# A two-layer attention and expert kernel: first modulation alone at the front, stacks loaded in groups, maxima moved inside SBUF, fewer filling products, new step order

**Trace summary.** The page is one execution under the profiler, slowest core; times in us unless marked ns, Lnnn a source line. Parts: engine busy times, 40 slices in busy tenths (PEclk is TensorE's granted clock), DMA queues, the critical chain, the costliest instruction groups (busy, mean ns, idle before and its releaser), DMA issues.

```text
span 716.6 us, 13429 instructions
## 1 busy us (share of the span) xinstructions
PE 680.3 (95%) x4759; PEld 356.4 (50%) x4759; DVE 459.4 (64%) x1079; ACT 351.5 (49%) x673; POOL 289.5 (40%) x323
## 2 busy tenths in 40 slices
PE   4989999999999869999989999999999999999996
PEld 2444322433543343334444445776676566676553
DVE  1548776765778869885445445866578765476553
ACT  0422667356245435546575652877364363843221
POOL 3431232122433322334441546155685534454553
PEclk9999999999999979999977999999999999999999
DMA  5378220412100432100400405122465720122210
GB/s 123 92 151 196 67 68 3 86 51 63 45 15 1 66 71 63 30 16 22 74 17 16 118 31 91 45 84 75 119 142 120 156 72 16 48 74 55 65 45 15
DMA packets 32250, 48.44 MB, mean 68 GB/s; under 512 B 5409, under 2 KB 19749, under 8 KB 30601
## 3 DMA queue, kind: packets, MB, share of 16 engines
q1 hardware_dynamic: 32184, 47.59, 28.7%
HBM read 39.60 MB, written 7.87 MB: 66 GB/s over the span
## 4 chain that ended last, share of the span: by engine, by line
PE 56%; DMA 1%; DVE 1%; SPq 1%; issue 1%; ACT 1%; POOL 1%; POOLq 0%; ACTq 0%; DVEq 0%
PE y_ps L1334 14%; PE room L1181 9%; PE room L1183 7%; PE room L1182 7%; PE side L1271 4%; PE room L1255 2%; PE side L1278 2%; PE room L1285 2%; PE room L1173 1%; DMA ks<-k_dram 1%; PE room L1230 1%; PE room L1233 1%; PE room L1296 1%; PE room L1206 1%; PE room L1309 1%
## 5 line engine op out<-in xcount | busy, mean ns | idle before, releaser
L840 POOL TENSOR_TENSOR hid_w<-hid,cw_all 128x512 f32<-128x512 f32 x128 | 165.0, 1290 | 171.8 <-DVE hid L1136 123.6
L1049 DVE TENSOR_REDUCE M<-room 128x1 f32<-128x384 f32 (+1 forms) x256 | 147.8, 618 | 47.9 <-PE room L1233 46.8
L932 ACT ACTIVATE probs<-room 128x512 f32<-128x512 f32 (+1 forms) x256 | 127.3, 545 | 68.3 <-PE room L1255 67.7
L957 ACT ACTIVATE silu<-room 128x512 f32<-128x512 f32 x136 | 81.4, 598 | 158.8 <-PE room L1183 149.9
L1181 PE MATMUL room<-h_hi,w_hi 128*128 128x512 f32 x272 | 155.5, 572 | 2.6 <-issue 1.6
L1127 DVE SCALAR_TENSOR_TENSOR silu<-silu,room 128x512 f32<-128x512 f32 x136 | 93.2, 686 | 100.1 <-ACT silu L957 99.0
L1334 PE MATMUL y_ps<-hid_w,w_dn 128*128 128x512 f32 x272 | 142.1, 605 | 1.6 <-POOL hid_w L840 1.2
L1136 DVE TENSOR_TENSOR hid<-silu,room 128x512 f32<-128x512 f32 x128 | 87.8, 686 | 32.6 <-PE room L1183 29.0
L1183 PE MATMUL room<-h_hi,w_lo 128*128 128x512 f32 x272 | 108.6, 399 | 0.0
L1182 PE MATMUL room<-h_lo,w_hi 128*128 128x512 f32 x272 | 108.4, 398 | 0.0
L813 POOL TENSOR_SCALAR_AFFINE_SELECT probs<-probs 128x512 f32<-128x512 f32 x64 | 40.7, 636 | 121.8 <-ACT probs L932 121.7
(11 more groups left out here) (136 smaller groups left out, 686.2 us busy)
## 6 DMA issues: line engine op xcount, KB each, us to landing
cw_all<-cw_dram SPq DMA_DIRECT2D x64, 256.0 KB, 3.6
w_raw<-wexp SPq DMA_DIRECT2D x17, 256.0 KB, 3.2
qs<-q_dram SPq DMA_DIRECT2D x32, 128.0 KB
q_dram<-q_parts SPq DMA_DIRECT2D x16, 192.0 KB, 3.6
k_dram<-k_parts SPq DMA_DIRECT2D x16, 192.0 KB, 2.8
ks<-k_dram SPq DMA_DIRECT2D x16, 192.0 KB
w_dn<-wexp SPq DMA_DIRECT2D x17, 128.0 KB, 2.8
qs<-q_dram SPq DMA_DIRECT2D x32, 64.0 KB
```

Source lines behind the costliest of these rows:

```text
L840: pool.tensor_tensor(hid_w[:, unit(j, n) % HOLD, :], hid[:, n % 2, :], cw_all[:, i % RING, :], ALU.mult).then_inc(f_hw, 1)
L932: act.activation(prob[:, i % 2, n % 4, lo:hi], into[:, lo:hi], ACT.Exp, scale=SCALE).then_inc(taking("scores", n, j), 1)
L957: act.activation(silu[:, n % 2, :], home("g", n, j)[:], ACT.Tanh, scale=0.5).then_inc(f_th, 1)
L1049: dve.reduce_max(M[:, t, pair, half:half + 1], into[:, lo:hi], AX.X).then_inc(taking("max", n, j), 1)
```

**Starting point.**

| what | value |
|---|---|
| median of 3 runs | 723.3 us (722.42 to 723.96) |
| profiled execution | 718.35 us, of it a span of 716.6 us |
| TensorE products, busy | 680.3 us (95%) |
| VectorE, busy | 459.4 us (64%) |
| ScalarE, busy | 351.5 us (49%) |
| GpSimd, busy | 289.5 us (40%) |
| filling products | 271, begun between 16.3 and 156.3 us; 71.9 us busy |
| mean granted TensorE clock | 0.98 of full |
| DMA | 48.44 MB; 28.7% of 16 engines' span on the main queue |

**Computes.**

```python
x = hidden_states                                    # (4, 512, 128)
for l in (0, 1):
    mod = (silu(c[l]) @ wmod[l]).reshape(4, 6, 1, 128)
    sa, ca, ga, sb, cb, gb = (mod[:, i] for i in range(6))
    ga = (2 * (ga >= 0) - 1) * maximum(abs(ga), 0.25)      # gb alike
    h = layernorm(x) * (1 + ca) + sa
    x = x + ga * attention[l](h)      # l = 0: band of +-256 keys; l = 1: windows of 64, step 32
    h = layernorm(x) * (1 + cb) + sb
    x = x + gb * experts[l](h)        # top 2 of 8, silu(g) * u; l = 0 also has a shared expert
```

**Modification.** The modulation of the first layer's attention has a step of its own ("mod"), from a load of two of the twelve blocks of modulation weights; the other ten blocks are loaded by a step behind the first key store and multiplied in "mod_rest", and the gates follow. The remaining weights and the later sequences are loaded by steps as well. Five small loads are issued by ScalarE's queue. The ones in the key stacks are written by memsets of the whole stack. A stack is loaded by transfers of 16 partitions each, for the first job in two groups of four head pairs. The rows of maxima go from SBUF to SBUF in six transfers and no longer through DRAM. Filling products take 60% of a gap under 2 us, or the gap less 0.8 us. The priorities of the steps (SOONER) are new, and the two memsets between the layers are a scheduled step.

```diff
+LATER = [(0, 1), (1, 0), (1, 1)]
+LOADS = [2, 1, 1, 1, 1, 1, 1, 1]
...
-    mT=("ACT", 0.6, 0.6, 0.2), m_store=("SP", 0.1, 0.1, 2.5), m_load=("SP", 0.2, 0.2, 2.5),
+    mT=("ACT", 0.6, 0.6, 0.2), m_load=("SP", 2, 2, 2.5),
...
-BEGIN = 14
-PATIENCE = 0.05
+BEGIN = {"norm": 6, "mod": 6.5}
+SHARE = 0.6
+LONG = 2
-SOONER = dict(start=[185, -148, 51, -289, -353, -64, -455, -120],
+SOONER = dict(start=[23, -11, -7, -89, 13, 21, 33, 14],
...
+    add(("zero", 0, B - 1), ("pv", N_PV[0] - 1, B - 1))
+    add(("mod", 0, 0))
+    add(("modT", 0, 0), ("mod", 0, 0))
+    chain(0, "mod_load mod_rest gates gate_store gate_load", [("k_store", 0, 0)])
+    add(("rest_load", 0, 0), ("mod_load", 0, 0))
+    for b in range(2, B):
+        add(("x_load", b, 0), ("q_load", LOADS[0] - 1, 0))
...
-            n = int((t - at) / SPIN)
+            gap = t - at
+            n = int((SHARE * gap if gap < LONG else gap - (1 - SHARE) * LONG) / SPIN)
...
-            sp.dma_start(X[:, 0], xs[:, 0]).then_inc(s_x[0], 16)
-            for l in range(LAYERS):
-                sp.dma_start(cT_sb[:, l, :], cT[l]).then_inc(s_c[l], 16)
-                sp.dma_start(wmod_sb[:, l, :, :].rearrange("p j f -> p (j f)"), wmod[l]).then_inc(s_c[l], 16)
...
-                    sp.dma_start(ks[i][r:r + PARTS, :, :].rearrange("p a s -> p (a s)"), ones_b).then_inc(s_ones, 16)
+            sp.dma_start(cT_sb[:, 0, :], cT[0]).then_inc(s_c, 16)
+            sp.dma_start(X[:, 0], xs[:, 0]).then_inc(s_x[0], 16)
+            sp.dma_start(wmod_rows[:, 0, 0:2 * D], wmod[0][:, 0:2 * D]).then_inc(s_wm, 16)
+            sp.dma_start(wq_sb[0][:], wq[0]).then_inc(s_w0, 16)
+            sp.dma_start(bq_sb[0][:], bq[0]).then_inc(s_w0, 16)
             sp.dma_start(X[:, 1], xs[:, 1]).then_inc(s_x[1], 16)
...
+            def load_stack(sp, to, src, rows, j, n, first, other, stored):
...
+                for half in range(2):
+                    for k, row in enumerate(rows):
+                        r = ROWS * half + 2 * HD * k
+                        sp.dma_start(to[r:r + 2 * HD, loads(j, n), :],
+                                     src[half, row:row + 2 * HD, loads(j, n), :]).then_inc(other if j else first[n], 16)
...
-                        sp.dma_start(to[r:r + 16, :], q_h[0:16, :]).then_inc(s_qs, 16)
-                        sp.dma_start(to[r + 16:r + 32, :], q_h[8:24, :]).then_inc(s_qs, 16)
-                        sp.dma_start(to[r + 32:r + 40, :], q_h[16:24, :]).then_inc(s_qs, 16)
-                        sp.dma_start(to[r + 40:r + 48, :], q_h[16:24, :]).then_inc(s_qs, 16)
+                    load_stack(sp, qs[j % STACKS], q_dram, (HD, 0, 0), j, n, s_qs0, s_qs, s_qw)
+                elif name == "k_load":
+                    load_stack(sp, ks[j % STACKS], k_dram, (0, HD, 0), j, n, s_ks0, s_ks, s_kw)
+                elif name == "mod_load":
+                    sp.dma_start(wmod_rows[:, 0, 2 * D:6 * D], wmod[0][:, 2 * D:6 * D]).then_inc(s_wm2, 16)
+                    sp.dma_start(wmod_rows[:, 1, :], wmod[1]).then_inc(s_wm2, 16)
...
-                elif name == "m_store":
...
-                    sp.dma_start(m_dram[rows_of(j, n), :], mT[0:MROWS // PHASES[j], :]).then_inc(s_mw, 16)
                 elif name == "m_load":
-                    sp.wait_ge(s_mw, 16 * phase(j, n + 1))
...
+                        for c in range(PARTS):
+                            r0, r1 = (PARTS * half + c) * n_pairs, ROWS * half + TOP + c
+                            sp.dma_start(qs[j % STACKS][r1:r1 + 1, pairs_of(j, n), :], mT[r0:r0 + n_pairs, :]).then_inc(s_mr, 16)
...
-            for l in range(LAYERS):
-                act.wait_ge(s_c[l], N_C)
-                act.activation(c_act[:, l, :], cT_sb[:, l, :], ACT.Silu).then_inc(s_cact, 1)
+            act.dma_start(cT_sb[:, 1, :], cT[1]).then_inc(s_c, 16)
+            for dst, src in ((wk_sb, wk), (bk_sb, bk), (wv_sb, wv)):
+                act.dma_start(dst[0][:], src[0]).then_inc(s_w0, 16)
...
+            dve.memset(ks[0][:].rearrange("p a s -> p (a s)"), 1.0).then_inc(s_one[0], 1)
...
                 elif name == "max":
-                    if n == 0:
-                        pe.wait_ge(s_qs, upto(j, DMA_Q, 128))
-                        pe.wait_ge(s_ks, upto(j, DMA_K, 96))
+                    if n * LOADS[j] % N_MAX[l] == 0:
+                        wait_loaded(pe, j, n * LOADS[j] // N_MAX[l])
```

More of the change, by code:

```diff
@@ L53 @@
 VALUES = 3
+LATER = [(0, 1), (1, 0), (1, 1)]
+GATES, GATES_T = 64, 384
 N_MAX = [T * PAIRS, T]
@@ L64 @@
 PHASES = [4, 2, 1, 1, 1, 1, 1, 1]
+LOADS = [2, 1, 1, 1, 1, 1, 1, 1]
 STEPS = dict(
+    zero=("POOL", 4, 4, 0.1), mod=("PE", 0.9, 0.9, 0.2), modT=("DVE", 0.3, 0.3, 0.1), mod_load=("SP", 1, 1, 2.5), mod_rest=("PE", 5, 5, 0.2),
+    gates=("DVE", 3.5, 3.5, 0.1), gate_store=("SP", 0.4, 0.4, 2.5), gate_load=("SP", 0.4, 0.4, 3),
+    rest_load=("SP", 7, 7, 3), x_load=("SP", 0.5, 0.5, 2.5),
     norm=("DVE", 1.8, 1.8, 1.9), xh=("ACT", 1.2, 1.2, 0.2), xT=("PE", 0.5, 0.5, 0.2), hT=("ACT", 0.8, 0.8, 0.2),
@@ L87 @@
     w_hi=("ACT", 0.6, 0.6, 0.2), w_lo=("POOL", 1.3, 1.3, 0.1))
-MOVED = dict(q_store=384, k_store=384, q_load=768, k_load=768, m_store=48, m_load=48, cw_store=16, cw_load=256,
+MOVED = dict(mod_load=640, gate_load=512, rest_load=800, x_load=256, q_store=384, k_store=384, q_load=700, k_load=700, m_load=48, cw_store=16, cw_load=256,
              out_store=256, w_load=384)
 PACE = 150
-BEGIN = 14
-PATIENCE = 0.05
+BEGIN = {"norm": 6, "mod": 6.5}
+PATIENCE = {"PE": 0.05, "DVE": 0.05, "ACT": 0.05, "POOL": 0.05, "SP": 0.05}
 SPIN = 0.23
+SHARE = 0.6
+LONG = 2
 STAGE_OF = {name: stage for stage, names in dict(
-    start="norm xh xT hT q q_hi q_rest q_mid q_low q_store q_load k k_hi k_rest k_mid k_low k_store k_load v v_copy bias fold", max="max take split_max max_T mT m_store m_load",
-    exp="scores exp cut pv oT", out="out_T att att_T attT project gated",
+    start="mod modT mod_load mod_rest gates gate_store gate_load rest_load x_load norm xh xT hT q q_hi q_rest q_mid q_low q_store q_load k k_hi k_rest k_mid k_low k_store k_load v v_copy bias fold", max="max take split_max max_T mT m_load",
+    exp="scores exp cut pv oT zero", out="out_T att att_T attT project gated",
     route="r_norm r_xh r_xT r_hT logits top gap route cw_T cwT cw_store",
@@ L102 @@
     for name in names.split()}
-SOONER = dict(start=[185, -148, 51, -289, -353, -64, -455, -120],
[L104 to L109, removed]
+SOONER = dict(start=[23, -11, -7, -89, 13, 21, 33, 14],
+              max=[112, 20, 8, 0, 14, 0, 3, 0],
+              exp=[1, -2, 0, 1, 6, 0, 0, -58],
+              out=[54, -2, 24, 8, 174, 126, 60, -25],
+              route=[-2, -1, 13, 1, 0, 0, 1, -93],
+              ffn=[-28, 0, 0, 0, 1, 0, -95, 40],
+              weights=[-285, -108, -137, -177, -142, -234, -167, -79])
 def followers():
@@ L136, in end @@
             return (name, count[JOBS[j - back][0]] - 1, j - back) if j >= back else None
-        add(("norm", 0, j), ("out", 0, j - B) if l else None, prior("xh"))
+        add(("norm", 0, j), ("out", 0, j - B) if l else ("x_load", j, 0) if j > 1 else None, prior("xh"))
         chain(j, "xh xT hT", [("norm", 0, j), prior("xT")])
-        after["hT", 0, j] += [x for x in (prior("q"), prior("k"), prior("v")) if x]
+        after["hT", 0, j] += [("modT", 0, 0)] + [x for x in (prior("q"), prior("k"), prior("v")) if x]
         for w in "qk":
@@ L143, in followers @@
             after[f"{w}_hi", 0, j] += [x for x in (prior(f"{w}_store"),) if x]
-            after[f"{w}_store", 0, j] += [x for x in (prior(f"{w}_load"),) if x]
+            after[f"{w}_store", 0, j] += [(f"{w}_load", LOADS[j - 1] - 1, j - 1)] if j else []
+            if j == B:
+                after[w, 0, j].append(("rest_load", 0, 0))
             after[f"{w}_load", 0, j] += [x for x in (end("scores", N_SCORE, STACKS),) if x]
+            for g in range(1, LOADS[j]):
+                add((f"{w}_load", g, j), (f"{w}_load", g - 1, j))
         add(("v", 0, j), ("hT", 0, j))
         add(("v_copy", 0, j), ("v", 0, j), end("pv", N_PV, VALUES))
-        add(("bias", 0, j), ("xh", 0, j), prior("bias"))
-        add(("fold", 0, j), prior("fold"), prior("project"))
+        add(("bias", 0, j), ("xh", 0, j), prior("bias"), ("gate_load", 0, 0), ("rest_load", 0, 0))
+        add(("fold", 0, j), prior("fold"), prior("project"), ("gate_load", 0, 0), ("rest_load", 0, 0))
         phases = PHASES[j]
@@ L152, in followers @@
         for n in range(N_MAX[l]):
-            add(("max", n, j), *[("q_load", 0, j), ("k_load", 0, j), last_T] if n == 0 else [("max", n - 1, j)],
+            add(("max", n, j), last_T if n == 0 else ("max", n - 1, j),
+                *[(f"{w}_load", n * LOADS[j] // N_MAX[l], j) for w in "qk" if n * LOADS[j] % N_MAX[l] == 0],
                 ("take", 2 * (n - LEAD) + 1, j) if n >= LEAD else None)
@@ L162, in followers @@
             add(("max_T", g, j), ("split_max", g, j))
-            add(("mT", g, j), ("max_T", g, j), before("m_store"))
```

(148 more changed lines are left out.)

122 lines of the change are left out of this document (25 added, 97 removed).

**Outcome.** Run time went down by 6.2%.

The changed kernel takes 676.88 us (median of 4 runs, 675.56 to 678.90) against 722.86 us of the kernel before: a ratio of 0.9377, 95% interval 0.9329 to 0.9425, or 46.0 us less. The profiled execution's span fell from 716.6 to 674.2 us, by 42.4; the profiled execution before (718.35 us) was quicker than the median of its kernel.

A forecast was written before the change was run, and what follows sets the result against it. TensorE was taken to bound the kernel behind the first expert products; ahead of them, how early the first pass of maxima begins. Terms 16 + 4 + 2 = 22 us off 723.3 gave 701 us, range 686 to 713.

The forecast's parts named there:

- Front: Ahead of the first maxima: normalisation and stack loads about 12 us earlier, first maxima 16 us earlier, nearly all reaching the end.
- the load: From begin of stack loads to first maximum: half the bytes save about 5 us, less 1 for later modulation weights beside them.
- Fillers and maxima: Fillers mostly stand in waits on other engines; thinning them and one trip per group of maxima take 4 us off.
- New order: New priorities may fill some of the later waits or open others: 2 us off.
- The way to slower: Ahead of the experts, thinner filling or worse order lowers TensorE's clock for 60 us: 30 us lost, about 731 us; slower 0.07.

**Why the direction was right and the size was not.**

The main cause of the 46.0 us is that the first attention pass begins 20.9 us earlier (its first products, the first maxima, come at 29.46 us instead of 50.35), in an order of steps with which nearly all of that reaches the end. Neither gave more than a quarter alone. The new order of steps in the kernel before took 714.2 us, 9.0 less than before; the new front (one small modulation alone ahead of the normalisation), loads, maxima and thinner filling with the old table of priorities took 711.9 us, 11.2 less. So some 26 us appeared only with both together, with the reservation that the old table does not restore the old order in the new program. Added one after the other, in medians: 723.1 us before, 714.2 with the new order alone (9.0), 690.5 with the new front, loads and maxima as well but whole gaps filled (23.7, about half), 676.9 with thinner filling too (13.6). In another sequence the shares would differ.

By place, in the profiled executions, 20.9 of the 42.4 us lie ahead of the first maxima and 24.2 behind the first expert product; the stretch between grew by 2.7 us, to 110.1. With the new order alone the part behind that product was 21.1 us shorter and the stretch between 17.6 us longer; in the changed kernel, thinner filling shortened the stretch between by 13.0 us.

- **Front, predicted 16 us earlier: the mechanism right, the size low.** The first maxima come 20.9 us earlier. The loads of the stacks were to begin 12 us earlier and begin 13.7 us earlier (22.12 instead of 35.85 us). The mis-sized term is the load: 4 us were counted for half the bytes, and from the begin of the loads to the first maxima it fell by 7.2 us, from 14.5 to 7.3. That nearly all of an earlier begin reaches the end held: with the gates put back ahead of the normalisation the first maxima came 11.5 us later and the kernel took 689.5 us, 12.6 more; with one group instead of two they came 6.0 us later and it took 686.6 us, 9.7 more, part of it lost to the lower clock that followed a wait of 6.79 us. It held with the new order only: with the old table of priorities the first maxima came at 29.2 us, and the kernel was still no more than 11.2 us ahead of the one before.
- **Fillers and maxima, predicted 4 us together: the step that failed.** It said that fillers "mostly stand in waits on other engines". With whole gaps filled again and nothing else changed the kernel took 690.5 us, 13.6 us more. Between the first maxima and the first expert product each filler put back costs 0.14 us, two thirds of the 0.22 us that it takes: the runs are sized for a gap that the model foresees, and where the data are there sooner, the product stands behind fillers. In that run the first maxima came at 32.22 us behind 19 fillers, without waiting for data; with thinner filling at 29.46. The Trainium skill's page "PSUM — Partial Sum Buffer" ("Engine vs sequencer instructions") says that matmuls start and complete in program order. By that rule a late filler delays every product behind it, and this trace agrees: of the 2.8 us, 1.0 arose at the first transposition, behind 16 fillers instead of 12, and some 0.8 behind the last 19; the 0.9 between are a longer issue of the query stack's loads (3.58 us instead of 2.67), which no run explains. The single trip of the maxima was worth nothing: through DRAM again, 676.3 us.
- **New order, predicted 2 us without a working: mis-sized.** Alone in the old kernel it gave 9.0 us. The trace before held what a better estimate needed: behind the first expert product TensorE ran out of expert work twice, and the granted clock stood at 0.60 and 0.50 in two stretches of 10 us, the lower level for much of them. With the new order alone that part of the span shrank from 558.8 to 537.7 us, but the first expert product came 16.8 us later. Some 3 us of that loss do not belong to the order: the fillers ahead of the first maxima ran out, TensorE idled 6.33 us, and the granted clock then stood at 0.70 in 50 to 60 us. With the old table of priorities in the changed kernel the dry stretches were back (4.44 and 5.69 us busy in two stretches of 10) and it took 711.9 us, 35.0 more. So the order is worth more with the early front than without it, and a sum of three separate terms could not hold that; how much of these 35 us belongs to the table, and how much to an order that fits the old dependencies, no run separates.
- **The way to slower.** It was that thinner filling lets the clock fall. The clock did fall, to 0.90 in 14 to 40 us and 0.96 in 40 to 60, together some 6.8 us at the lower level, half of which, 3.4 us, is lost work. With whole gaps filled it was 0.92 and 0.91 in 30 to 50 us, 3.4 us at the lower level. So in this part at most 1.7 us more were lost with thin filling, against the 13.6 us that it gave.

The sum of terms measured in the chain, 23.7 + 13.6 + 9.0 = 46.3 us, stands against the forecast of 22; the time fell below the range's lower end of 686 us. Not tried apart were the shape of the transfers (16 partitions each) and the two memsets between the layers as a step of their own.

**What to carry to other kernels.**

Look in a profile for the stretches where the bounding engine runs dry in the middle, and add to their idle time what the lower clock takes afterwards: that is what a better order can win. Here, behind the first expert product, TensorE was idle for 21 us, and some 14 us were lost to the lower clock in 250 to 270 and 360 to 390 us; that part became 24 us shorter. Filling work in an in-order queue is not free where the gap is only modelled; leave slack in it, and test it by one run with the filling doubled or halved. A priority table goes with one dependency graph: with the front moved and the old table kept, this kernel won 11.2 us instead of 46.

**What the runs showed of the hardware.**

With the first job's stacks in one group TensorE idled 6.79 us, and the granted clock then stood at 0.54 and 0.50 in the two stretches of 10 us from 30 us on, though TensorE was fully busy in the second: the lower level, 1.2 GHz, outlasted the wait.

How much the shape of the transfers did for the loads stays open. With one group, in transfers of 16 partitions, the first maxima came 13.5 us after the begin of the loads, with weights loaded beside the stacks; in the kernel before, with transfers of 8 to 24 partitions, they came after 14.5. The DMA engines moved 157 GB/s at a busy share of 1.01 in the first case (22 to 35 us) and 152 GB/s at 0.83 in the second (36 to 50 us); in the changed kernel, with transfers of 16 partitions too, 158 GB/s at 0.60 (22 to 29 us). The Trainium skill's page "DMA: Bandwidth & Descriptors" ("Why a DMA increments its semaphore by 16 and not by 1") says that a transfer is spread over the largest number of engines up to 16 that divides the slowest dimension of both its source and its destination. No run here shows what that is worth, as none changes the shape alone.
